# A chain of eight mixer and expert layers on one core: absolute weights of two rounds paired on GpSimd, and the third loop in three lagged stages over three images

## The chip, the cores and the metric

The kernel runs on one core of a Trainium2 chip. The metric is the device time of one execution in microseconds (us), as the median of several runs. One execution was also recorded by the hardware profiler; all rows below are from it.

## The reference, cut to what matters

The input is eight images of 32 x 32 positions with 128 channels (1024 tokens of 128 values an image). Six layers follow one another, each added to its own input:

```
x = x + L0(_gn(x))      # retention: qk = (q k^T) * mask; qk /= clip(sum|qk|, 1, 50000); out = qk v; norm; gelu; Wo
x = x + L1(_gn(x))      # quantized 3x3 convolution
t = t + L2_attn(_ln(t)) # gated windowed sum
t = t + L2_ffn(_ln(t))  # 16 experts, top 2, scatter and gather of rows
t = t + L3_attn(_ln(t)) # windows of 32 tokens, 4 heads of 32, rolled by 16
t = t + L3_ffn(_ln(t))  # graph attention over 524288 edges gates 4 experts
```

Two pieces matter here. In L0, eight heads have a full 1024 x 1024 table of weights an image; the division by `sum|qk|` needs the absolute value of every weight, and the sum over keys. In L3_attn, each image goes through: the sum of its two weighted expert rows, a LayerNorm, three projections, four heads of 32 x 32 softmax, the product with the values, an output projection, another LayerNorm, and 16 features a token for the graph layer.

## The kernel before, in words

Five engines (TensorE = PE, VectorE = DVE, ScalarE = ACT, GpSimd = POOL, SyncE = SP, which issues most DMAs) run a list of instructions each, in the order of the code, and wait for each other with semaphores. No planner is in it: the order in the code is the order on the engine.

**The first loop (L0 and L1).** `retention` on each engine goes through 32 rounds an image. A round handles four heads against 128 keys and 512 queries: 4 PE matmuls make scores (L959), DVE multiplies them by the mask out of PSUM (L1990, four 128x512 operations), ACT takes their absolute values (L1567, four `Abs` of 128x512 into `a_slots[r % 2]`), PE multiplies the masked weights with the values (`mix`, L971) and, one round later, sums the absolute values over the keys by 4 matmuls with a table of ones (`norm`, L982). Eight rounds (one pass) add up in bank 5; `take_sums` on DVE (L1903) then forms the divisor. The lagged work of the image behind and the image ahead (`beside`) is put between the rounds: projections, rotations, part norms, the convolution. GpSimd has only that side work: rotations (`rotate_add`, L795), `part_rest` (L800), `divide` (L805) and `scale_rows` (L809), the last two on the values that ACT's L1503 has made. The loop is unrolled for image 0, for image 7 and the last tail; the six images between run in a hardware loop, one image a turn.

**The middle.** The second loop (L2_attn and routing), the sort of the pairs of token and expert on DVE (L2235) beside the expert stage (PE, ACT, and GpSimd's L874), and the placing of the rows.

**The third loop (L3_attn and the features).** Before the change every engine goes through one image after the other: GpSimd gathers 16 blocks of 128 expert rows (L891), DVE weights and adds them (L2306, L2307), PE transposes them (L1289), DVE adds the residual (L2312), LayerNorm `layer_norm` follows across PE, ACT and DVE (L1279, L1593 to L1599, L2028, L2035), then the projections (L1299 on PE, L1716 on ACT; values L1304, L2323), then for each of 8 blocks of 128 tokens `softmax_in` (L2331 to L2334 on DVE), four `Exp` on ACT (L1729), `softmax_out` (L2339, L2340), four transposes (L1328), a copy (L1723) and the product with the values (L1333); then the output projection (L1338, L2354), the second LayerNorm and the features (L1345, L2366). Between them lie the counting chunks of the graph layer: `spread_chunk` on DVE (L2283) and `count_chunk` on PE (L1266), nine an image.

After the loop come the edges and the experts of the graph layer. The change leaves them as they are but for one semaphore.

Of the kernel before, what the change touches and what calls it, by code (L numbers as in the profile page):

```python
# [20 lines left out]
ALU = mybir.AluOpType  # L21
# [3 lines left out]
P = 128  # L25
# [60 lines left out]
VECG, HEAD_OPS, TAIL_OPS, VEC2, VECB, VECC, VECF = 5, 7, 17, 12, 4, 22, 41  # L86
# [29 lines left out]
def build(nc, t_in, out_fm):  # L116
    ctx = ExitStack()
    with ctx:
# [132 lines left out]
        absolute = sem("absolute")  # L251
        norms = sem("norms")
# [55 lines left out]
        def norm_halves(b, k):  # L308

            return b * (2 * LN) + (2 * k + (IMAGES - 1) * 2 * LN if k >= LN else 2 * k)  # L310
# [73 lines left out]
        w4_in = sem("w4_in")  # L384
# [68 lines left out]
        x_next = L2["h0"][:, 0:L]  # L453
        zeros = L1["p"][:, 0:HALF]
# [83 lines left out]
        def _(sp):  # L538
# [174 lines left out]
            def store_last(b):  # L713
                sp.wait_ge(ln_done, norm_halves(b, 3) + 2)
# [8 lines left out]

            for dst, name in ((m1, "m1"), (m2, "m2")):
                sp.dma_start(dst, t_in[name]).then_inc(w2_in, 16)
            sp.dma_start(x_next, image(last_dram, 0)).then_inc(x2_in, 16)
            with sp.Fori(0, IMAGES - 1) as b:
                sp.wait_ge(ln_src, b * 2 + (IMAGES + 1))
                sp.dma_start(x_next, image(last_dram, b + 1)).then_inc(x2_in, 16)
                store_last(b)  # L730
            store_last(IMAGES - 1)
# [7 lines left out]
            sp.dma_start(rlast, src_dram[LAST_SRC:LAST_SRC + 1, :].broadcast_to([P, VALS])).then_inc(w4_in, 16)  # L739
            sp.dma_start(select_in, t_in["select12"]).then_inc(w4_in, 16)  # L740
# [38 lines left out]
        def _(pool):  # L779
# [31 lines left out]
            def retention(b, attend, head, tail):  # L811
                if tail:
                    divide(b - 1, 3)
                    scale_rows(b - 1, 2)
                if head:
                    rotate_add(b + 1, 0, 0)
                if head:
                    rotate_add(b + 1, 0, 1)
                if attend:
                    divide(b, 0)  # L820
                if tail:
                    scale_rows(b - 1, 3)
                if head:
                    part_rest(b + 1, 0, 0)
                    part_rest(b + 1, 0, 1)
                if head:
                    rotate_add(b + 1, 1, 0)
                if attend:
                    divide(b, 1)
                    scale_rows(b, 0)  # L830
                if head:
                    rotate_add(b + 1, 1, 1)
                    part_rest(b + 1, 1, 0)
                if head:
                    part_rest(b + 1, 1, 1)
                if attend:
                    divide(b, 2)
                    scale_rows(b, 1)
# [40 lines left out]
            pool.wait_ge(cnt_step, 1)  # L879
            pool.partition_all_reduce(counts_max[:], counts[:], P, bass.bass_isa.ReduceOp.max).then_inc(cnt_step, 1)  # L880


            pool.wait_ge(x2_in, 16 * IMAGES + 16)
            with pool.Fori(0, IMAGES) as b:
                pool.tensor_copy(rows_now, pair_row[:, bass.ds(b, 1), :].rearrange("p a j -> p (a j)"))\
                    .then_inc(rows_copied, 1)
                pool.wait_ge(rows_copied, b + (IMAGES + 1))
                pool.wait_ge(ln_src, b * 2 + (IMAGES - 1))
                take_wait(place_step, 0, b * 2 + 2 * IMAGES)
# [3 lines left out]
                pool.wait_ge(made_in, b * (16 * PAIRS) + 16 * PAIRS)  # L893
                take_wait(place_step, 0, b * 2 + (2 * IMAGES + 1))
# [28 lines left out]
        def _(pe):  # L923
# [52 lines left out]
            def norm(b, r):  # L976
                ps, a = divmod(r, BLOCKS)
                if a == 0:
                    since(pe, sum_step, b * (4 * PASSES) + (4 * ps - 3))
                pe.wait_ge(absolute, b * UNITS + (r + 1) * PER_GROUP)  # L980
                for j in range(PER_GROUP):
                    last = pe.matmul(banks[ROWS * j:ROWS * (j + 1), 5, :], ones[:, 0:ROWS],  # L982
                                     a_slots[r % 2][:, j, :], start=(a == 0), stop=(a == BLOCKS - 1))
# [117 lines left out]
            def retention(b, attend, head, tail, fresh=False):  # L1101
                for r in range(ROUNDS):
# [7 lines left out]
                    if attend and r:  # L1110
# [1608 lines left out]
```

## Time and profile before

| what | value |
|---|---|
| median of 3 runs | 4443.7 us (4438.24 to 4447.79) |
| profiled execution, its own time | 4442.6 us |
| its span, first to last instruction | 4440.8 us |
| mean granted TensorE clock | 0.815 |
| PE / DVE / ACT / POOL busy | 3094.5 / 2726.1 / 1705.9 / 1462.2 us |

The span is all but 1.8 us of the execution's time. Busy times are sums over the whole program, which has stages with different limits; what a change in one stage is worth has to be read from that stage. A granted clock of 1.00 is 2.4 GHz and 0.50 is 1.2 GHz.

### The profile page before, as it was taken

The page shows a single profiled execution, that of the slowest core. Times are in us where ns is not written, and L with a number is a line of the kernel's source. Part 1 is how long each engine was busy: PE and PEld are TensorE (multiplying, and loading weights), DVE is VectorE, ACT ScalarE, POOL GpSimd, SP SyncE. Part 2 cuts the span into 40 slices and gives each one's busy share as a digit, 9 for nine tenths or more (in the row PEclk, how much of TensorE's full clock was granted, in tenths as well). Part 3 has the DMA queues.
Part 4 walks back from the last instruction along what each step waited for, and adds up shares of the span by engine and source line. Part 5 has one row for each costly group of instructions (what it writes and reads, how often), then busy time and mean ns, then how long its engine had stood idle before and what let it go on. Part 6 is the DMA issues. An engine that isn't in the chain of part 4 may idle for free.

```text
span 4440.8 us, 50144 instructions
## 1 busy us (share of the span) xinstructions
PE 3094.5 (70%) x13839; PEld 1480.8 (33%) x13839; DVE 2726.1 (61%) x3869; ACT 1705.9 (38%) x3327; POOL 1462.2 (33%) x1280
## 2 busy tenths in 40 slices
PE   1898899889846637660467667657778768667647
PEld 0222222222212226550244444423334334333322
DVE  2677787777737779999455555503534434444467
ACT  0687787777845625450234343321111111000000
POOL 0111121111003459991312211055344354455500
PEclk9999999999976659995566666678889889888878
DMA  6544334441311127761011000111111010000014
GB/s 211 138 129 120 74 89 119 126 125 40 90 58 60 68 87 227 219 203 47 24 35 36 27 25 25 31 39 25 26 22 22 19 20 22 12 4 4 4 47 180
DMA packets 247333, 319.22 MB, mean 72 GB/s; under 512 B 52300, under 2 KB 183436, under 8 KB 246680
## 3 DMA queue, kind: packets, MB, share of 16 engines
q1 hardware_dynamic: 217496, 296.77, 22.0%
q0 software_dynamic: 29696, 20.97, 3.0%
q14 instruction: 100, 0.82, 0.1%
q8 instruction: 41, 0.67, 0.1%
HBM read 170.95 MB, written 146.67 MB: 72 GB/s over the span
## 4 chain that ended last, share of the span: by engine, by line
PE 27%; another core or an unknown queue 14%; issue 11%; DVE 11%; POOL 6%; ACT 2%; DMA 2%; DVEq 0%; SPq 0%; POOLq 0%; ACTq 0%
PE banks L1388 10%; POOL arena L874 5%; PE banks L1266 2%; PE banks L1379 2%; PE banks L1328 2%; PE banks L1373 1%; DVE arena L2054 1%; PE banks L1279 1%; DVE arena L2283 1%; DVE arena L2331 1%; DVE mx L2333 1%; POOL sorted_dram L861 1%; PE banks L1299 1%; DVE arena L2340 1%
## 5 line engine op out<-in xcount | busy, mean ns | idle before, releaser
L1388 PE MATMUL banks<-arena 128*128 128x512 f32 (+1 forms) x1920 | 791.3, 560 | 171.8 <-DVE arena L2433 114.7
L2433 DVE TENSOR_TENSOR arena<-arena,banks 128x1280 f32<-128x1280 f32 x320 | 465.9, 1485 | 651.0 <-remote 393.9
L1388 PEld LDWEIGHTS banks<-arena 128*128 128x128 f32 x1920 | 388.5, 204 | 634.5 <-issue 494.3
L1990 DVE TENSOR_TENSOR keys<-banks,arena 128x512 f32<-128x512 f32 x512 | 317.8, 683 | 116.2 <-PE banks L959 76.6
L1990 DVE TENSOR_TENSOR arena<-banks,arena 128x512 f32<-128x512 f32 x512 | 317.9, 682 | 90.0 <-PE banks L959 68.8
L783 POOL TENSOR_TENSOR pool_spare<-pool_spare 128x1 f32<-128x1 f32 x54 | 14.8, 274 | 1083.8 <-DVE edges_now L2398 639.0
L906 POOL DMA_INDIRECT arena<-src_dram,edges_now x336 | 318.1, 947 | 105.8 <-issue 105.6
L906 POOL DMA_INDIRECT arena<-dst_dram,edges_now x336 | 317.8, 946 | 102.5 <-issue 102.5
L874 POOL TENSOR_TENSOR arena<-arena 128x256 f32<-128x256 f32 x144 | 339.0, 2388 | 20.1 <-ACT arena L1700 19.9
L1567 ACT ACTIVATE arena<-arena 128x512 f32<-128x512 f32 x512 | 286.2, 620 | 149.2 <-PE banks L982 82.0
L2235 DVE TENSOR_TENSOR keys<-keys 128x2048 f32<-128x2048 f32 x132 | 340.2, 2617 | 2.3
L959 PE MATMUL banks<-arena 96*128 96x512 bf16 x1024 | 291.5, 399 | 50.0 <-DVE arena L1990 40.8
L1567 ACT ACTIVATE keys<-keys 128x512 f32<-128x512 f32 x512 | 279.8, 618 | 91.1 <-PE banks L982 88.6
L1379 PE MATMUL banks<-arena 128*128 128x512 f32 x256 | 151.2, 683 | 201.1 <-ACT arena L1753 190.6
L1758 ACT ACTIVATE keys<-banks,mb 128x512 f32<-128x512 f32 x64 | 44.0, 687 | 554.1 <-remote 333.7
L805 POOL TENSOR_TENSOR work<-work,keys 128x512 f32<-128x512 f32 x32 | 41.0, 1282 | 550.0 <-ACT keys L1503 550.0
L959 PEld LDWEIGHTS banks<-arena 96*128 96x128 bf16 x1024 | 81.8, 99 | 363.9 <-DVE arena L1990 142.1
L1753 ACT ACTIVATE arena<-banks,mb 128x512 f32<-128x512 f32 x128 | 86.5, 687 | 241.4 <-PE banks L1373 105.2
L1242 PE MATMUL banks<-arena 128*128 128x128 f32 x584 | 104.1, 302 | 95.7 <-POOL arena L874 95.7
L1745 ACT ACTIVATE arena<-arena 128x64 f32<-128x64 f32 x21 | 5.4, 257 | 427.8 <-DVE arena L2418 427.6
L1593 ACT ACTIVATE work<-work 128x512 f32<-128x512 f32 x32 | 20.2, 631 | 371.8 <-DVE work L2028 367.4
L982 PE MATMUL banks<-keys,ones 128*32 128x512 f32 x1024 | 146.5, 643 | 23.3 <-ACT keys L1567 23.3
(391 smaller groups left out, 5752.1 us busy)
## 6 DMA issues: line engine op xcount, KB each, us to landing
sorted_dram<-zeros SPq DMA_DIRECT2D x8, 8192.0 KB, 26.8
arena<-in_w SPq DMA_DIRECT2D x150, 384.0 KB, 4.0
arena<-parts_dram SPq DMA_DIRECT2D x192, 128.0 KB, 4.9
experts_dram<-keys SPq DMA_DIRECT2D x64, 256.0 KB
keys<-experts_dram SPq DMA_DIRECT2D x8, 2048.0 KB, 8.5
parts_dram<-nodes SPq DMA_DIRECT2D x16, 768.0 KB, 3.3
slot_out_dram<-arena SPq DMA_DIRECT2D x40, 256.0 KB, 4.4
arena<-sorted_dram SPq DMA_DIRECT2D x150, 64.0 KB, 3.3
```

The source lines that it names most:

```text
L874: pool.tensor_tensor(slot_hid[:, j % RING], slot_silu[:, j % RING], slot_up[:, j % RING], ALU.mult)\
L906: pool.indirect_dma_start(to[:, s, t, :], None, table[:, :], bass.IndirectOffsetOnAxis(edges_now[:, s, n, t:t + 1].bitcast(U32), 0)).then_ ...
L959: pe.matmul(banks[:, j, :], k_st[0:STACK, head, a * P:(a + 1) * P], q_st[0:STACK, head, halves(qh)], start=True, stop=True).then_inc(score ...
L982: last = pe.matmul(banks[ROWS * j:ROWS * (j + 1), 5, :], ones[:, 0:ROWS], a_slots[r % 2][:, j, :], start=(a == 0), stop=(a == BLOCKS - 1))
L1242: last = pe.matmul(banks[:, 4 + j % 2, 0:C], slot_hid[:, j % RING, n * P:(n + 1) * P], staged[:, j, 2 * HIDDEN + n * C:2 * HIDDEN + (n + 1 ...
L1266: last = pe.matmul(banks[:, bank, 0:NB], count_low[:, r, :, t], count_high[:, r, :, t], start=start and t == 0, stop=stop and t == CHUNK - ...
L1379: pe.matmul(banks[:, 6 + i % 2, :], m2[:, e, c, :], mh[:, 2 * (i % 2) + c, :], start=(c == 0), stop=(c == CHUNKS - 1)).then_inc(m_out, 1)
L1388: last = pe.matmul(banks[:, bank, 0:part.shape[1]], ohl[:, s, t, :], part, start=False, stop=False, skip_group_check=True)
L1567: act.activation(a_slots[r % 2][:, j, :], p_slots[r % 2][:, j, :], ACT.Abs).then_inc(absolute, 1)
L1990: dve.tensor_tensor(p_slots[r % 2][:, j, :], banks[:, j, :], table[:, PER_GROUP * g + j, at:at + HALF], ALU.mult).then_inc(masked, 1)
L2235: dve.tensor_tensor(vo[:, t], vi[:, 0], vi[:, 1], ALU.max if t else ALU.min).then_inc(sort_step, 1)
L2433: dve.tensor_tensor(rh[:, t % RH], oha[:, s, t:t + 1, :].broadcast_to([P, VALS, NB]), vals[:, t, :].unsqueeze(2).broadcast_to([P, VALS, NB ...
```

## The change

Two parts.

**First loop.** GpSimd gets `add_pairs(b, r)`: for each odd round r, four additions `a_slots[1] += a_slots[0]` of 128x512, each after ACT's `Abs` of the odd round. PE's `norm` runs only for odd rounds (64 matmuls an image in place of 128) and waits for the four additions. ACT's `Abs` of an even round waits for the additions of the pair before (they have read `a_slots[0]`), that of an odd round for the `norm` of the pair before. GpSimd's side work keeps its order, but is tied to rounds (2, 6, 10, 12, 18, 22, 26) and stands between the additions.

**Third loop.** `window_turn` handles three images at once: image b + 1 enters (gathered rows, residual, first LayerNorm, projections), image b attends (8 steps of softmax), image b - 1 leaves (output projection, second LayerNorm, features). Two turns are unrolled ahead, six run as a hardware loop of three iterations with two turns each, two are unrolled behind. The weighting and adding of the gathered rows goes from DVE to GpSimd (`gather_made`), and the first gather goes ahead of the all-reduce that follows the sort. The similarity of four heads becomes four matmuls over 128 rows with a zero-padded `q_of` into one bank, for which ACT writes q in 8 copies of 32 partitions in place of 2 of 128.

```diff
+            def add_pairs(b, r):
+                for j in range(PER_GROUP):
+                    pool.wait_ge(absolute, b * UNITS + r * PER_GROUP + (j + 1))
+                    pool.tensor_tensor(a_slots[1][:, j, :], a_slots[1][:, j, :], a_slots[0][:, j, :], ALU.add).then_inc(paired, 1)
...
+            def retention(b, attend, head, tail):
+                for r in range(ROUNDS):
+                    if attend and r % 2:
+                        add_pairs(b, r)
+                    beside(b, r, attend, head, tail)
...
             def norm(b, r):
                 ps, a = divmod(r, BLOCKS)
-                if a == 0:
+                if a == 1:
                     since(pe, sum_step, b * (4 * PASSES) + (4 * ps - 3))
-                pe.wait_ge(absolute, b * UNITS + (r + 1) * PER_GROUP)
+                pe.wait_ge(paired, b * (UNITS // 2) + (r // 2 + 1) * PER_GROUP)
...
-                    if attend and r:
+                    if attend and r and r % 2 == 0:
                         norm(b, r - 1)
...
-                            since(act, norms, b * ROUNDS + (r - 1))
+                            if r % 2:
+                                since(act, norms, b * (ROUNDS // 2) + r // 2)
+                            else:
+                                since(act, paired, b * (UNITS // 2) + (r // 2 - 1) * PER_GROUP + j + 1)
...
+            def gather_made(m):
...
+                pool.tensor_tensor(made, made, weight.unsqueeze(2).broadcast_to([P, PAIRS, C]), ALU.mult).then_inc(made_summed, 1)
+                pool.wait_ge(made_summed, m * 2 + 1)
+                pool.tensor_tensor(made[:, 0:BLOCKS], made[:, 0:BLOCKS], made[:, BLOCKS:PAIRS], ALU.add)\
+                    .then_inc(made_summed, 1)
...
+            gather_made(0)
+            pool.wait_ge(cnt_step, 1)
+            pool.partition_all_reduce(counts_max[:], counts[:], P, bass.bass_isa.ReduceOp.max).then_inc(cnt_step, 1)
...
+            def window_turn(b, s, leave, attend, enter, chained):
...
+                for k in range(BLOCKS):
+                    if k and attend:
+                        softmax_out(go, b, k - 1)
+                    if k == 0 and leave:
+                        softmax_out(go, b - 1, BLOCKS - 1)
+                    if attend:
+                        softmax_in(go, b, k)
+                    if enter:
+                        if k == 0:
+                            enter_x(go, b + 1, 1 - s)
+                        if k == 1:
+                            center(enter_halves(b + 1), 6, x_entered[1 - s], xc_entered)
+                        if k == 4:
+                            dve.wait_ge(ln_centered, enter_halves(b + 1) + 2)
+                            normalise(enter_halves(b + 1), xc_entered, xc_entered, sq_entered)
+                    if leave:
+                        if k == 0:
+                            take_counts(b - 1)
+                        if k == 2:
+                            leave_x(go, b - 1)
+                        if k == 4:
+                            center_leave(leave_halves(b - 1))
+                        if k == 6:
+                            dve.wait_ge(ln_centered, leave_halves(b - 1) + 2)
+                            normalise(leave_halves(b - 1), xn, xc, rs)
+                    if attend:
+                        for n in COUNT_AT[k]:
+                            spread_next(go, b, n)
+                if enter:
+                    take_values(b + 1, 1 - s)
+                if leave:
+                    take_features(go, b - 1)
```

GpSimd's list in the first loop, for image 0, before the change (L795 rotates, L800 is `part_rest`, L805 divides, L809 scales the rows):

```order
L795 TENSOR_TENSOR keys<-keys 128x512 x2
L805 TENSOR_TENSOR work<-work,keys 128x512
L800 TENSOR_TENSOR keys<-keys,nodes 128x1024
L800 TENSOR_TENSOR nodes<-keys,nodes 128x1024
L795 TENSOR_TENSOR keys<-keys 128x512
L805 TENSOR_TENSOR work<-work,keys 128x512
L809 TENSOR_TENSOR work<-work 128x512
```

The same place after the change (L843 is the pair addition, L824 rotates, L829 is `part_rest`, L834 divides, L838 scales):

```order
L843 TENSOR_TENSOR keys<-keys,arena 128x512 x12
L824 TENSOR_TENSOR keys<-keys 128x512
L843 TENSOR_TENSOR keys<-keys,arena 128x512 x8
L824 TENSOR_TENSOR keys<-keys 128x512
L834 TENSOR_TENSOR work<-work,keys 128x512
L829 TENSOR_TENSOR keys<-keys,nodes 128x1024
L843 TENSOR_TENSOR keys<-keys,arena 128x512 x4
L829 TENSOR_TENSOR nodes<-keys,nodes 128x1024
L843 TENSOR_TENSOR keys<-keys,arena 128x512 x12
```

The side work has kept its order, and the pair additions now stand between its parts: a `divide` that waits for ACT holds up the additions behind it.

PE's list at the start of image 0's rounds, before (L959 scores, L971 mix, L982 norm):

```order
L959 MATMUL banks<-arena 128x512 x4
L971 MATMUL banks<-arena 32x512 x4
L982 MATMUL banks<-keys,ones 32x512 x4
L959 MATMUL banks<-arena 128x512 x4
L941 MATMUL banks<-keys,wqk 128x512
L971 MATMUL banks<-keys,arena 32x512 x4
L982 MATMUL banks<-arena,ones 32x512 x4
```

And after (L1013 scores, L1025 mix, L1036 norm):

```order
L1013 MATMUL banks<-arena 128x512 x4
L1025 MATMUL banks<-arena 32x512 x4
L1036 MATMUL banks<-keys,ones 32x512 x4
L1013 MATMUL banks<-arena 128x512 x4
L995 MATMUL banks<-keys,wqk 128x512
L1025 MATMUL banks<-keys,arena 32x512 x4
L1013 MATMUL banks<-arena 128x512 x4
```

The `norm` behind the even rounds' mix is gone; the one that is left reads `a_slots[1]` (keys) alone.

PE's list in the third loop after the change, in the unrolled turn in which image 0 attends and image 1 enters (L1333 transposes gathered rows, L1320 counts, L1388 transposes weights, L1380 is the similarity, L1340 a mean of the LayerNorm, L1399 the product with the values):

```order
L1333 MATMUL banks<-ident,arena 128x128 x8
L1320 MATMUL banks<-arena 128x64 x16
L1388 MATMUL banks<-ident,arena 128x128 x4
L1380 MATMUL banks<-arena 128x128 x4
L1340 MATMUL banks<-arena,mean_all 128x512 x2
L1320 MATMUL banks<-arena 128x64 x16
L1399 MATMUL banks<-arena 32x128 x4
L1388 MATMUL banks<-ident,arena 128x128 x4
L1380 MATMUL banks<-arena 128x128 x4
```

Before, the eight steps of the softmax stood alone between the projections and the output projection; now the LayerNorms, transposes and counting chunks of two other images stand between them.

## Rows read from the trace of the kernel before

**Rows 1.** Windows of the first and third loop: stretch, length, busy (count), PEclk, DMA, GB/s.
```profile
143.30:1238.70 1095.40, 986.51 (x5701) 294.38 (x5699) 845.90 (x1446) 862.53 (x1418) 171.96 (x117) 0.94 0.38 104
2143.00:2875.40 732.40, 511.49 (x2976) 337.78 (x2976) 402.20 (x664) 284.14 (x769) 128.69 (x134) 0.63 0.09 28
```

**Rows 2.** Timeline of DVE at round 1 of images 0, 1 and 6.
```profile
148.08 0.81 DVE L1884 TENSOR_SCALAR keys<-keys,small 128x1024 f32<-128x1024 f32 x1
...
265.68 0.81 DVE L1884 TENSOR_SCALAR keys<-keys,small 128x1024 f32<-128x1024 f32 x1
...
972.28 0.81 DVE L1884 TENSOR_SCALAR keys<-keys,small 128x1024 f32<-128x1024 f32 x1
```

**Rows 3.** Timeline of PE over one round of the first loop, and after a pause.
```profile
583.43 1.04 PE L982 MATMUL banks<-arena,ones 128*32 128x512 f32 x8
584.40 1.04 PE L959 MATMUL banks<-arena 96*128 96x512 bf16 x4
585.37 1.06 PE L971 MATMUL banks<-arena 128*32 128x512 f32 x8
586.25 1.04 PE L982 MATMUL banks<-keys,ones 128*32 128x512 f32 x8
...
594.79 1.93 PE L982 MATMUL banks<-keys,ones 128*32 128x512 f32 x8 [2.71 <-ACT keys L1567]
```

**Rows 4.** Timeline of PE at a loop turn's first rounds, and its last norm.
```profile
542.99 1.07 PE L982 MATMUL banks<-keys,ones 128*32 128x512 f32 x8
...
555.41 1.04 PE L982 MATMUL banks<-keys,ones 128*32 128x512 f32 x8
...
1237.68 1.06 PE L982 MATMUL banks<-keys,ones 128*32 128x512 f32 x8 [0.65 <-ACT keys L1567]
```

**Rows 5.** Timeline of ACT in the first loop.
```profile
546.49 0.63 ACT L1567 ACTIVATE arena<-arena 128x512 f32<-128x512 f32 x1 [3.95 <-issue]
...
584.54 2.19 ACT L1567 ACTIVATE arena<-arena 128x512 f32<-128x512 f32 x4 [1.45 <-PE banks L982]
...
591.62 1.04 ACT L1485 ACTIVATE nodes<-keys 128x1024 bf16<-128x1024 f32 x1
```

**Rows 6.** Timeline of POOL in the first loop.
```profile
591.36 1.28 POOL L805 TENSOR_TENSOR work<-work,keys 128x512 f32<-128x512 f32 x1 [9.50 <-ACT keys L1503]
...
593.82 2.15 POOL L800 TENSOR_TENSOR keys<-keys,nodes 128x1024 f32<-128x1024 f32 x1
```

**Rows 7.** Timeline of DVE at round 25, around the side work.
```profile
505.78 0.69 DVE L1903 SCALAR_TENSOR_TENSOR keys<-arena,banks 128x512 f32<-128x512 f32 x1 [0.84 <-PE banks L982]
...
511.65 1.88 DVE L1990 TENSOR_TENSOR arena<-banks,arena 128x512 f32<-128x512 f32 x3
```

**Rows 8.** Timeline of DVE in the softmax of the third loop.
```profile
2542.68 0.17 DVE L2334 TENSOR_SCALAR mx<-mx 128x4 f32<-128x4 f32 x1
...
2544.57 0.18 DVE L2339 RECIPROCAL mx<-mx 128x4 f32<-128x4 f32 x1 [0.20 <-ACT arena L1729]
...
2546.68 0.69 DVE L2331 SCALAR_TENSOR_TENSOR arena<-banks,arena 128x512 f32<-128x512 f32 x1 [1.21 <-PE banks L1328]
...
2548.43 0.69 DVE L2340 TENSOR_TENSOR arena<-arena,mx 128x512 f32<-128x512 f32 x1
```

**Rows 9.** Lines by form, four images of the third loop: busy, mean ns | idle before.
```profile
L1345 PE MATMUL banks<-wgat,work 128*128 128x16 f32 x64 | 14.0, 370 | 0.0
L1304 PE MATMUL banks<-wqkv,arena 128*128 128x128 f32 x64 | 7.8, 275 | 0.0
```

**Rows 10.** Timeline of DVE and POOL at the first gathered image.
```profile
2143.04 2.29 DVE L2306 TENSOR_TENSOR arena<-arena 128x2048 f32<-128x2048 f32 x1 [22.72 <-DMA arena<-slot_out_dram,arena]
...
2143.05 2.34 POOL L783 TENSOR_TENSOR pool_spare<-pool_spare 128x1 f32<-128x1 f32 x1 [1.78 <-DMA arena<-slot_out_dram,arena]
```

**Rows 11.** Sources L2235 and L874: ns min/median/max, first and last start.
```profile
L2235 DVE TENSOR_TENSOR keys<-keys x132: 2284/2698/2818, 1696.4 to 2101.1; 128x2048 f32<-128x2048 f32 x132
...
L874 POOL TENSOR_TENSOR arena<-arena x144: 728/2767/8321, 1661.5 to 2007.9; 128x256 f32<-128x256 f32 x144
```

More of the change, by code:

```diff
@@ L813, in retention @@
                     divide(b - 1, 3)
                     scale_rows(b - 1, 2)
-                if head:
+                if r == 6 and head:
                     rotate_add(b + 1, 0, 0)
[L817 to L824, printed above, removed]
-                    part_rest(b + 1, 0, 1)
@@ L826, in retention @@
[L826 to L831, printed above, removed]
+                if r == 10:
+                    if head:
+                        rotate_add(b + 1, 0, 1)
+                    if attend:
+                        divide(b, 0)
+                    if tail:
+                        scale_rows(b - 1, 3)
+                    if head:
+                        part_rest(b + 1, 0, 0)
@@ new lines, in var_enter, with mean_leave @@
+            def var_enter(m):
+                for h in range(HALVES):
+                    pe.wait_ge(ln_squared, enter_halves(m) + (h + 1))
+                    pe.matmul(banks[:, 6 + h, :], mean_all[:], sq_entered[:, halves(h)], start=True, stop=True).then_inc(ln_var, 1)
+            def mean_leave(b):
+                pe.wait_ge(ln_src, left(b))
+                for h in range(HALVES):
+                    pe.matmul(leaving(h), mean_all[:], x[:, halves(h)], start=True, stop=True).then_inc(ln_mean, 1)
@@ new lines, in project_back, with features @@
+            def project_back(b):
+                pe.wait_ge(pv_copied, b * 2 + 2)
+                since(pe, gat_ready, b)
+                for h in range(HALVES):
+                    pe.matmul(leaving(h), wout[:], xs[:, h, :], start=True, stop=True).then_inc(wout_mm, 1)
+            def features(b):
+                pe.wait_ge(ln_done, leave_halves(b) + 2)
+                for k in range(BLOCKS):
+                    last = pe.matmul(banks[:, 1, k * GF:(k + 1) * GF], xn[:, k * P:(k + 1) * P], wgat[:],
@@ L1350, in _ @@
+            window_turn(-1, 1, False, False, True)
+            window_turn(0, 0, False, True, True)
+            with pe.Fori(0, IMAGES // 2 - 1) as pair:
+                for s in range(2):
+                    window_turn(pair * 2 + (s + 1), 1 - s, True, True, True)
+            window_turn(IMAGES - 1, 1, True, True, False)
+            window_turn(IMAGES, 0, True, False, False)
             pe.wait_ge(bound_step, 1)
@@ new lines, in _ @@
+            before = window_turn(-1, 1, False, False, True, VECF) - VECF
+            before = window_turn(0, 0, False, True, True, before)
+            with dve.Fori(0, IMAGES // 2 - 1) as pair:
+                for s in range(2):
+                    assert window_turn(pair * 2 + (s + 1), 1 - s, True, True, True, before - VECF) == before
+            before = window_turn(IMAGES - 1, 1, True, True, False, before - VECF)
+            window_turn(IMAGES, 0, True, False, False, before - VECF)
+            dve.wait_ge(gat_ready, IMAGES)
@@ L2379, in _ @@
+            dve.wait_ge(cnt_taken, IMAGES)
+            settle()
             go = once
```

478 lines of the change are left out of this document (273 added, 205 removed).

## The prediction

> **What bounds the kernel now.** I read first the busy time of each engine in stretches, because the change touches two stages with nothing in common; then the timelines of each engine inside them.
>
> In the first loop PE is busy for 986.5 of 1095.4 us at a clock of 0.94, with DVE and ACT near 850 and GpSimd at 172 [rows 1]. PE sets the pace there. In the third loop nobody does: 732.4 us, of which PE is busy 511 at a clock of 0.63, DVE 402, ACT 284 [rows 1]; the engines wait for each other in turn. So a change of order can win much there, while in the first loop only work taken from PE can, and only if nothing else becomes longer than PE's list.
>
> The first loop image by image: image 0 takes 265.68 - 148.08 = 117.6 us, a full turn (972.28 - 265.68) / 5 = 141.3 [rows 2]; image 7 ends at 1238.7 [rows 4], which is 1238.7 - (972.28 + 141.3) = 125.
>
> **First loop: what is taken away.** A norm costs PE 584.40 - 583.43 = 0.97 us, a score 0.97, a mix 0.88 [rows 3]. Sixteen norms an image go: 15.5 us of a full turn's 141.3. If PE stays the bound, the loop gains 16 x 0.97 x 8 = 124 us.
>
> **First loop: the new ring.** Before, an `Abs` waited for a norm one round back and GpSimd was in nobody's way. Now norm -> `Abs` of the next odd round -> four GpSimd additions -> norm is closed: the `Abs` of an odd round waits until the norm has read `a_slots[1]`, the norm until GpSimd has written it. One `Abs` is 0.63 [rows 5]. GpSimd starts `divide` and `scale_rows`, two-input operations of 128x512 like the addition, at 591.36 and is through at 593.82: 1.23 each [rows 6]. Four additions, each behind its own `Abs`, take 4 x 1.23 + 0.1 = 5.0. With 1.0 for the norm and 0.3 of semaphores an ordinary pair of rounds takes 7.0, below the 8.8 (141.3 / 16) of now.
>
> But GpSimd's side work stands in the same list, and `divide` waits for ACT. From the end of a round's `Abs` group (584.54 + 2.19 = 586.73) to the start of `divide` (591.36) lie 4.63 us of ACT work [rows 5, 6]. Round 2's side work (likewise 18 and 26) stands ahead of round 3's additions, so the pair that ends there takes: 0.66 to the last `Abs` + 4.63 + 2.46 for divide and scale + 5.0 for the additions = 12.8. In round 10 `part_rest` follows behind ACT's part, which ends at 592.66 [rows 5], and costs 2.15 more [rows 6]: 14.9. Rounds 12 and 22 wait for a part alone: 0.66 + 1.04 + 0.17 + 2.15 + 5.0 = 9.0. The pair at the turn's start takes 555.41 - 542.99 = 12.4 now [rows 4], mostly ACT's start, and keeps it. Sum of a turn: 3 x 12.8 + 14.9 + 2 x 9.0 + 12.4 + 9 x 7.0 = 146.7.
>
> Three smaller terms. DVE has 511.65 - 505.78 = 5.9 us of side work at round 25 [rows 7], which delays the `Abs` of that pair beyond the ring: +2.5. After a pause PE's norm group took 1.93 instead of 0.97 [rows 3], at half clock; five long waits a turn, +0.9 each: +4.5. PE's own long side pieces, which now meet the ring at random, +4 (an estimate between 0 and 8). A full turn becomes 157.7, +16.4; six of them +98. Image 0 has no `divide` in round 2, so a ring of 133.4, +4 for these terms: +19. Image 7 has no `part` work ahead: 135 + 6.5, 141.7 against 125: +17. **First loop: +134.** Both ends: with none of the small terms the turns are at +5.4 (+32), image 0 at +16, image 7 at +10, together +58; with half of them +97, the lower end that I use. Upwards, if each pair's additions are held up once by DVE for the 0.41 us that DVE loses to a GpSimd operation [rows 11], 16 x 8 x 0.41 = 52 come on top: +186.
>
> **Third loop: what moves.** DVE is busy 402.2 / 8 = 50.3 us an image of 91.6 [rows 1]. The weighting (2.29, [rows 10]) and the add of half its size go to GpSimd, so 46.8 are left, with gaps between dependent instructions about 49. The first image's wait of 22.72 us [rows 10] goes, since the gather now runs beside the sort's tail.
>
> What DVE still waits for in a turn. `Exp` takes 2544.57 - 2542.85 = 1.72 [rows 8], softmax in and out 2549.12 - 2546.68 = 2.44 [rows 8]. In most of the eight steps a counting chunk (2.0) or a LayerNorm half lies behind `softmax_in` and covers the 1.72. Not covered are: step 0, 1.7 (similarity behind the transposes of the entering rows); step 1, 2.9 and step 2, 2.8 (PE's means, the output projection of the leaving image behind its last product); steps 3 and 4, 3.2 (ACT's logarithm and root with their table loads); step 7, 10.8: `Exp` 1.7, the q copies, eight instead of two at 0.63 [rows 5] = 5.0, the k projection 0.9, the features 1.8 before which nothing else is issued (half of L1345's 8 x 0.37, [rows 9], at full clock), the values 1.0 (half of 8 x 0.275, [rows 9]). Together 21.4: a turn of 49 + 21.4 = **70** at full clock. With every PE piece at half clock it is 88. Now the loop runs at 0.63 [rows 1]; a third more of PE's work per time should bring it to some 0.8: +3.
>
> GpSimd's multiplication and addition are some 3 x 2.15 = 6.4 us an image by [rows 6]. Against DVE they cost something: L2235 has a minimum of 2.28 us and a median of 2.70 while L874 runs beside it (1696 to 2008) [rows 11]. That is 0.41 a GpSimd operation whose shortest is 0.73, a share of 0.56: 0.56 x 6.4 adds +3. **A turn: 76** instead of 91.6.
>
> Here a rule speaks against the change. GpSimd's one-column L783 took 2.34 us, as long as DVE's L2306 that began with it [rows 10]: a small operation was held until the large one ended. The Trainium skill, "SBUF — State Buffer", section "SBUF: two separate sides", says why: DVE operations with two SBUF inputs and GpSimd share one port pair, locked for a whole instruction, and the loser blocks. The row in which GpSimd loses agrees; the one in which DVE loses (0.41 of 0.73) shows less than a full block. By the rule DVE would lose all 6.4 us a turn and not 3.6: 79, and rival 4 below would be the case.
>
> Sum of the third loop: DVE is free at 2143.04 - 22.72 = 2120.3 [rows 10]; memset, gathers and the first multiplication beside the sort's last operations cost it some 11 (27 x 0.41). Entering image 0 takes 30, turn 0 without a leaving image 64, six turns 456, turn 7 without an entering one 49, the last 27: an end at 2758 against 2875.4 [rows 1]. **Third loop: -117** (a turn of 69: -166; of 83: -68).
>
> Edits at nothing: the merged semaphore and the new order of SP's loads (the input image is wanted a turn later than it is loaded; if not, some 4 us once), and one bank in place of two for transposed weights (its wait lies within ACT's list, counted in the turn).
>
> **Sum.** 4442.6 + 134 - 117 = 4460, against a profiled run that lies 1.1 us under the median of the runs: 4460 to 4461. I say 4461.
>
> **The rivals.**
> 1. *The third loop wins more than the first loses* (faster). If PE comes to full clock in the turn, as it does in [rows 3], and GpSimd's operations fall into DVE's waits, a turn is 69 (-166); with the first loop at its lower end (+97) the time is 4374. It decides once a turn is below 73 or the ring below 155. For it: 41 us of waits an image to be had. Against it: the long step 7 and the clock of 0.63.
> 2. *The additions are hidden, PE stays the bound* (faster by much): -124 - 117, 4200. For it: GpSimd is busy only 172 of 1095 us. Against: the ring above, with 9.50 us of waiting ahead of a `divide` [rows 6].
> 3. *The two parts cancel* within 9 us: 4443.
> 4. *GpSimd and DVE hold each other up* (slower by more): DVE loses all of the 6.4 us, and GpSimd's two operations each start a DVE operation later, which lasts up to 2.34 [rows 10], so that the next image enters late: a turn of 76 + 3 + 2 x 2 = 83 (-68); in the first loop +186. That gives 4561. For it: [rows 10, 11]. Against it: DVE's commonest operation in the first loop, L1990, has one input in PSUM.
>
> **How the numbers follow.** Chances: forecast (net +9 to +60) 0.41, rival 1 0.33, rival 2 0.03, rival 3 0.11, rival 4 0.12. Two large terms of opposite sign leave a wide range: from rival 1 (4374) to short of rival 4, 4380 to 4540; the forecast alone is 4453 to 4505. A measurement of this kernel tells about 0.2% (9 us) from no change. Slower 0.41 + 0.12 = 0.53, same 0.11, faster 0.36.
>
> **What would show it.** The first loop must end near 1375 instead of 1239, with PE idle before the norms and the releaser a GpSimd addition; image starts 157 us apart; GpSimd busy some three quarters of the loop; the longest gaps between norms at rounds 2, 10, 18, 26. A loop that ends before 1239 refutes the ring. In the third loop the entering images must be 76 us apart, with DVE's longest wait at the end of a turn, ahead of the values (L2323's counterpart), and a clock near 0.8. What would make it wrong: a turn near 69 or a ring in which ACT's invert is ready before GpSimd comes to it, so that 4.63 is not paid.

## The result, and the profile after

The changed kernel takes 4543.35 us (median of 8 runs, 4523.2 to 4556.04) against 4445.74 for the kernel before (8 runs, 4438.24 to 4452.19): a ratio of 1.0218, with a 95% interval of 1.0199 to 1.0237. That is slower by 98 us; the forecast was 4461, in a range of 4380 to 4540. The profiled execution took 4535.75 us, 93 more than that of before.

The two stages, in the windows view (columns as in [rows 1]):

```profile
146.00:1391.00 1245.00, 936.04 (x4671) 258.69 (x4670) 892.07 (x1443) 891.63 (x1416) 825.63 (x629) 0.88 0.34 91
2378.00:2880.00 502.00, 388.51 (x2194) 299.37 (x2195) 289.94 (x462) 232.31 (x609) 127.99 (x104) 0.74 0.10 30
```

PE's busy time in the first loop has fallen by 50 us, GpSimd's has risen from 172 to 826, and the loop is 150 us longer: PE now stands idle for 309 us of it, before for 109. (Sixteen norms fewer an image were to take 124 us from PE; the granted clock was 0.88 here and 0.94 before.) Its last norm shows the end, and what it waited for (timeline of PE; against [rows 4]):

```profile
1389.58 1.93 PE L1036 MATMUL banks<-keys,ones 128*32 128x512 f32 x8 [4.96 <-POOL keys L843]
```

It ends at 1389.58 + 1.93 = 1391.5; 1391.5 - 1238.7 = +152.8 for the first loop. The images start as the timeline of DVE says, the counterpart of [rows 2]:

```profile
148.42 1.16 DVE L2037 TENSOR_SCALAR keys<-keys,small 128x1024 f32<-128x1024 f32 x1
...
286.69 1.75 DVE L2037 TENSOR_SCALAR keys<-keys,small 128x1024 f32<-128x1024 f32 x1
...
603.26 0.81 DVE L2037 TENSOR_SCALAR keys<-keys,small 128x1024 f32<-128x1024 f32 x1
...
763.74 0.81 DVE L2037 TENSOR_SCALAR keys<-keys,small 128x1024 f32<-128x1024 f32 x1
```

Image 0 takes 138.3 (forecast 137), a full turn 160.5 (forecast 157.7).

The sort's last operation starts at 2256.7 instead of 2101.1 and the third loop ends some 86 us later than before, at 2961 (DVE's L2494 starts at 2960.45) instead of 2875.4. From the sort's end the loop has become about 70 us shorter; -117 was forecast. Entering images are (2809.98 - 2377.99) / 5 = 86.4 us apart (DVE's L2459), not 76. The rest of the 93 us, some 7, lies behind the loop and is within the spread of the runs.

### The profile page after: what moved, and what is told of

Read it like the earlier page. It is cut to its first block, busy times and chain, and to the rows that moved or that the text cites. A ratio compares the mean times of both kernels' runs of the same rounds, so it can differ in the third digit from the quotient of the medians.

```text
span 4533.9 us, 48895 instructions
## 1 busy us (share of the span) xinstructions
PE 3069.0 (68%) x12815; PEld 1511.3 (33%) x12815; DVE 2769.9 (61%) x3838; ACT 1766.2 (39%) x3383; POOL 2196.2 (48%) x1809
## 4 chain that ended last, share of the span: by engine, by line
PE 26%; another core or an unknown queue 14%; issue 9%; DVE 9%; POOL 7%; ACT 3%; DMA 2%; SPq 0%; DVEq 0%; POOLq 0%; ACTq 0%
PE banks L1500 10%; POOL arena L918 4%; PE banks L1320 2%; PE banks L1491 2%; PE banks L1380 1%; PE banks L1485 1%; DVE arena L2423 1%; DVE arena L2193 1%; POOL sorted_dram L905 1%; ACT arena L1831 1%; POOL arena L931 1%; PE banks L1288 1%; PE banks L1388 1%; PE banks L1296 1%
## 5 line engine op out<-in xcount | busy, mean ns | idle before, releaser
L843 POOL TENSOR_TENSOR keys<-keys,arena 128x512 f32<-128x512 f32 x512 | 654.2, 1310 | 241.8 <-ACT keys L1682 241.8
L1682 ACT ACTIVATE arena<-arena 128x512 f32<-128x512 f32 x512 | 313.1, 628 | 276.6 <-POOL keys L843 144.5
L1013 PE MATMUL banks<-arena 96*128 96x512 bf16 x1024 | 317.9, 411 | 119.6 <-DVE arena L2143 108.8
L1036 PE MATMUL banks<-keys,ones 128*32 128x512 f32 x1024 | 156.4, 686 | 147.3 <-POOL keys L843 146.3
L1013 PEld LDWEIGHTS banks<-arena 96*128 96x128 bf16 x1024 | 84.6, 100 | 469.8 <-DVE arena L2143 251.4
L1860 ACT ACTIVATE arena<-arena,mx 128x128 f32<-128x128 f32 x256 | 99.6, 391 | 302.3 <-DVE mx L2436 277.0
L1320 PE MATMUL banks<-arena 128*128 128x64 bf16 x1152 | 152.3, 307 | 88.4 <-DVE arena L2423 79.8
L1320 PEld LDWEIGHTS banks<-arena 128*128 128x128 bf16 x1152 | 143.0, 148 | 115.0 <-DVE arena L2423 92.4
```

Of the source, the lines that this page charges most:

```text
L843: pool.tensor_tensor(a_slots[1][:, j, :], a_slots[1][:, j, :], a_slots[0][:, j, :], ALU.add).then_inc(paired, 1)
L1013: pe.matmul(banks[:, j, :], k_st[0:STACK, head, a * P:(a + 1) * P], q_st[0:STACK, head, halves(qh)], start=True, stop=True).then_inc(score ...
L1320: last = pe.matmul(out, count_low[:, r, :, t], count_high[:, r, :, t], start=start and t == 0, stop=stop and t == CHUNK - 1, skip_group_ch ...
L1682: act.activation(a_slots[r % 2][:, j, :], p_slots[r % 2][:, j, :], ACT.Abs).then_inc(absolute, 1)
```

## Why the first loop is slower: the ring

GpSimd's timeline through the rounds 1 to 3 of a full turn (L843 adds, L834 divides, L838 scales):

```profile
606.86 4.97 POOL L843 TENSOR_TENSOR keys<-keys,arena 128x512 f32<-128x512 f32 x4 [8.08 <-ACT keys L1682]
617.12 1.27 POOL L834 TENSOR_TENSOR work<-work,keys 128x512 f32<-128x512 f32 x1 [5.29 <-ACT keys L1615]
618.36 1.27 POOL L838 TENSOR_TENSOR work<-work 128x512 f32<-128x512 f32 x1
619.59 4.94 POOL L843 TENSOR_TENSOR keys<-keys,arena 128x512 f32<-128x512 f32 x4
```

And PE's norms of the rounds 1 to 11 and 17 to 27 of that turn (a norm stands for an odd round and ends its pair):

```profile
611.88 1.07 PE L1036 MATMUL banks<-keys,ones 128*32 128x512 f32 x8
...
624.59 1.94 PE L1036 MATMUL banks<-keys,ones 128*32 128x512 f32 x8 [4.30 <-POOL keys L843]
...
633.72 1.04 PE L1036 MATMUL banks<-keys,ones 128*32 128x512 f32 x8
...
641.09 1.04 PE L1036 MATMUL banks<-keys,ones 128*32 128x512 f32 x8
...
648.39 1.06 PE L1036 MATMUL banks<-keys,ones 128*32 128x512 f32 x8
...
663.15 1.93 PE L1036 MATMUL banks<-keys,ones 128*32 128x512 f32 x8 [9.40 <-POOL keys L843]
...
687.99 1.04 PE L1036 MATMUL banks<-keys,ones 128*32 128x512 f32 x8
...
699.41 1.06 PE L1036 MATMUL banks<-keys,ones 128*32 128x512 f32 x8 [1.05 <-POOL keys L843]
...
711.17 1.46 PE L1036 MATMUL banks<-keys,ones 128*32 128x512 f32 x8
...
718.45 1.07 PE L1036 MATMUL banks<-keys,ones 128*32 128x512 f32 x8 [0.21 <-POOL keys L843]
...
735.60 1.19 PE L1036 MATMUL banks<-keys,ones 128*32 128x512 f32 x8
...
744.74 1.06 PE L1036 MATMUL banks<-keys,ones 128*32 128x512 f32 x8 [1.17 <-POOL keys L843]
```

The pair with a `divide` at round 2 takes 624.59 - 611.88 = 12.7 (forecast 12.8), the one of round 10 takes 14.8 (14.9), ordinary ones 7.3 and 7.4 (7.0). But the pairs that end at rounds 19 and 27, also forecast at 12.8, take 11.4 and 9.1. Four additions take 4.9 to 5.0 (5.0), and GpSimd waits 5.29 for ACT's inversion ahead of the `divide` (4.63). The norm of 624.59 runs at half clock, 1.94 us at a granted 0.50, as the forecast's small term had it; only one other norm of the turn does in full (663.15), where the term had five.

Where the forecast is short: the nine pairs that it calls ordinary and prices at the ring's 7.0. Those that end at rounds 21 and 25 take 711.17 - 699.41 = 11.8 and 735.60 - 718.45 = 17.2. Such pairs were long before the change too, when there was no ring (timeline of PE of the kernel before, rounds 19 to 25 of a turn):

```profile
486.55 1.04 PE L982 MATMUL banks<-keys,ones 128*32 128x512 f32 x8
...
496.88 1.96 PE L982 MATMUL banks<-keys,ones 128*32 128x512 f32 x8
...
504.65 1.07 PE L982 MATMUL banks<-keys,ones 128*32 128x512 f32 x8
...
517.28 1.04 PE L982 MATMUL banks<-keys,ones 128*32 128x512 f32 x8
```

They took 10.3 for round 21 and 12.6 for round 25 (11.0 and 13.5 in the next turn). What is new at round 25 is in DVE's list (timeline of DVE, while GpSimd adds from 720.29 to 726.12):

```profile
719.59 0.69 DVE L2056 SCALAR_TENSOR_TENSOR keys<-arena,banks 128x512 f32<-128x512 f32 x1
720.31 1.81 DVE L2058 TENSOR_TENSOR keys<-keys,arena 128x512 f32<-128x512 f32 x1
722.04 0.14 DVE L2116 COPY small<-banks 128x1 f32<-128x1 f32 x1
722.22 1.04 DVE L2118 TENSOR_TENSOR small<-small 128x1 f32<-128x1 f32 x1
...
723.49 1.52 DVE L2120 TENSOR_SCALAR work<-work,small 128x1024 f32<-128x1024 f32 x1
725.04 1.64 DVE L2121 TENSOR_SCALAR work<-work 128x1024 f32<-128x1024 f32 x1
...
729.12 2.47 DVE L2143 TENSOR_TENSOR arena<-banks,arena 128x512 f32<-128x512 f32 x4
```

Before, L2058, L2118, L2120 and L2121 took 0.69, 0.16, 0.75 and 0.69 us. Each is now 0.8 to 1.1 us longer, somewhat less than one addition of 1.23: each seems to wait out the rest of an addition. The copy out of PSUM does not. From 719.59 to the next masking at 729.12 DVE needs 9.5 us, where it needed 5.9 before [rows 7]: 3.7 us more, about what the pair has grown by.

This agrees with the Trainium skill, "SBUF — State Buffer", section "SBUF: two separate sides": of a GpSimd operation and a DVE operation that has two SBUF inputs or runs in a 2-port mode, the one that starts first holds the shared pair of ports for its whole instruction. (That L2120 and L2121, with one tensor input each, run in such a mode is not shown here.) It agrees too that the masking, with one input in PSUM, keeps its 0.68 beside the additions, 0.67 to 0.69 over the whole loop.

## The experiments

The chips differ, and the kernel before took 4447 to 4469 us in the calls below; so ratios to it are compared, each with its 95% interval. Lines of a run that are shown have that run's own line numbers.

**The parts alone.** The first loop's part with the old third loop:

> The first loop's part alone, with the kernel before's third loop (one semaphore merged to make room). Theory: the parts add up, the ring costs 150 us: 4590 to 4605 where the kernel before takes 4445 to 4458. Rival (the parts worsen each other): below 4570.

Measured: 4606.25, ratio 1.034 (1.0304 to 1.0376). The third loop's part with the old first loop:

> The third loop's part alone, on the kernel before. Theory: the two parts add up, and the third loop is worth the 70 us by which it is shorter in the changed kernel, less some 8 us behind it: 4380, turns of 86 us. Rival (the third loop is worth what was forecast and something of the first loop's part takes it back): 4330.

Measured: 4405.7, ratio 0.9879 (0.9841 to 0.9918; the theory's 4380 is 0.985 of 4446, the rival's 4330 is 0.974), turns of 89.1. +3.40% and -1.21% make +2.19%, the change's own 2.18%: the parts add up, +151 and -54 us. So there are two opposite terms, as forecast, and the question is the size of each. One thing to keep in mind for the third loop: six profiled runs below and above have the same one, and in them it takes 701 to 720 us from the start of the sort's last operation (774 before, so 54 to 73 less), with turns of 85.9 to 89.1.

**Shorter rings.** With `divide` and `scale_rows` behind the additions:

```diff
-            def beside(b, r, attend, head, tail):
-                if r == 2 and tail:
+            def late(b, r, attend, head, tail):
+                if r == 3 and tail:
                     divide(b - 1, 3)
                     scale_rows(b - 1, 2)
...
                         add_pairs(b, r)
+                    late(b, r, attend, head, tail)
                     beside(b, r, attend, head, tail)
```

The divisions and scalings of rounds 10, 18 and 26 move to 11, 19 and 27 in the same way.

> The changed kernel, but divide and scale_rows stand behind the additions of the round and not ahead of them. Theory (ring): the 2.46 us of these two leave the ring at four places a turn, some 2 us each since they now lie beside norm and Abs; 8 us a turn, 4543 - 55 = 4488. Rival (the additions are slow because DVE holds GpSimd up, and the order does not matter): 4535 to 4550.

Measured: 4507.23, ratio 1.0101 (1.0047 to 1.0156), 52 us less than the change's ratio gives. The order on GpSimd does cost time, as the ring says. What remains of the loss is the larger part; that it lies with ACT's inversion, which stands ahead of the `Abs` on ACT in any case, is argued and not tested.

With half of the additions' columns (`a_slots[1][:, j, 0:256]`):

> The changed kernel, but GpSimd adds only 256 of the 512 columns of each head, so that half of the even rounds' sums is left out. PE's list stays as in the changed kernel (16 norms fewer than before). Theory (ring): each addition takes some 0.65 instead of 1.23, each pair 2.3 less, the ring falls to 110 us a turn, under PE's 126, and what is left are PE's waits at rounds 2, 10, 18 and 26; a turn of 130 to 138, 4543 - 8 x 26 = 4335, with 4300 to 4370 open. Rival (the norm's place in PE's list or the slower clock costs it, not the length of the additions): above 4450.

Measured: 4419.59, ratio 0.9913 (0.9879 to 0.9947). Four additions take 2.8 us now:

```profile
574.85 2.79 POOL L843 TENSOR_TENSOR keys<-keys,arena 128x256 f32<-128x256 f32 x4 [2.76 <-ACT keys L1682]
```

The length of the additions is thus most of the loss (1.0218 to 0.9913, 136 us), against the rival; what DVE loses beside them goes with it. But my number was 85 us too low: a turn is about 143, not 130 to 138. What I had taken for the ring's sum falls to 112 and for PE's list to 126, yet the turn is neither. Over four turns (windows view, from DVE's operation at round 1 of image 2 to that of image 6; the kernel before, then this run):

```profile
403.94:972.28 568.34, 506.97 (x2884) 153.15 (x2884) 436.18 (x750) 440.50 (x720) 94.65 (x64) 0.94 0.38 105
411.18:986.32 575.14, 465.12 (x2372) 136.71 (x2372) 445.91 (x750) 448.55 (x720) 281.60 (x320) 0.91 0.38 103
```

PE works 42 us less and the four turns are no shorter. So a turn follows neither PE's list nor the ring's sum, which speaks against PE's list as what set the pace before the change. I take it that each pair has a chain of its own, with too little slack between rounds to pay one pair's wait with the next pair's spare time; what paces a pair where no ring does is not shown.

With two heads of four by GpSimd, the others by PE in each round:

> The changed kernel, but GpSimd adds only two of the four heads; the other two are summed by PE for each round as before. Theory (ring): every pair loses 2 x 1.23 us of additions, the ring falls to about 107 us a turn, below PE's list of some 134, and PE is the bound again, with waits at the long pairs: a turn of 134 to 142, 4340 to 4390 in all. Rival (what costs is that GpSimd adds beside DVE and ACT at all, or that PE falls to half clock): half of the loss stays, 4450 to 4480.

Measured: 4471.46, ratio 1.0021 (0.9997 to 1.0045), where the rival's figure lay. But the run was not what I took it for. Timeline of PE, a norm of two heads and then one of four:

```profile
550.98 1.03 PE L1039 MATMUL banks<-arena,ones 128*32 128x512 f32 x4
...
555.77 1.04 PE L1039 MATMUL banks<-keys,ones 128*32 128x512 f32 x8
```

Two heads take as long as four, so PE saves nothing by this edit and its list is that of before; the waits for GpSimd at the long pairs come on top (a turn of 150). The run decides nothing between theory and rival; it is the half columns that speak against the rival.

With pairs only where the ring is short:

```diff
+        PAIRED = (5, 7, 9, 15, 17, 21, 29, 31)
...
-                    if attend and r % 2:
+                    if attend and r in PAIRED:
                         add_pairs(b, r)
...
```

> The changed kernel, but GpSimd pairs only the rounds ending at 5, 7, 9, 15, 17, 21, 29 and 31, where none of its divisions or part sums stands ahead of the additions; the other eight pairs go by two norms as in the kernel before. Theory (the loss is paid at the pairs whose ring holds ACT's inversion and GpSimd's side work; an ordinary ring of 7.0 fits under PE's 8 a pair): PE's list is 8 x 0.97 shorter than before, a turn of 134 to 139 against 141.3, the first loop 20 to 60 us shorter than in the kernel before: 4340 to 4385. Rival (each ring costs, since norm, Abs and additions follow each other with PE waiting at the head of its list): a turn of 145 or more, above 4420.

Measured: 4397.74, ratio 0.989 (0.9859 to 0.992), that is the third loop's part and nothing else. The same four turns as above:

```profile
408.23:970.97 562.74, 488.01 (x2628) 144.01 (x2628) 443.85 (x750) 444.46 (x720) 258.24 (x192) 0.93 0.39 105
```

A turn is 562.74 / 4 = 140.7 against 568.34 / 4 = 142.1 of the kernel before; image 0 is 5.4 us longer (123.0 against 117.6), and the loop ends 1.9 us earlier. The short pairs cost next to nothing, so nearly the whole loss lies in the other eight; but of the 7.8 us a turn that PE was to save only 1.4 come back. My theory had the loss right and the gain wrong: PE's busy time falls by 19 us over the four turns and the time by 5.6, so most of what is taken from PE turns into waits, of which there were some 14 us a turn already (986.5 busy of 1095 us, [rows 1]).

**The third loop.** Its turn in the changed kernel, by what DVE waits for (waits view from 2378 to 2880 us, some six turns: total, times, longest):

```profile
DVE arena L2484 <- PE banks L1371: 89.9, 11, 14.4
DVE arena L2181 <- PE banks L1340: 26.5, 8, 5.3
DVE work L2471 <- remote: 26.4, 5, 9.9
DVE arena L2459 <- PE banks L1333: 13.7, 10, 3.0
```

L2484 takes the values at the turn's end: 14.4 ahead of it where I had 10.8. L2471 adds the leaving image's residual: up to 9.9 where I had 2.8. And a piece of one turn, with GpSimd's multiplication beside it (timelines of DVE and POOL):

```profile
2575.83 1.89 DVE L2471 SCALAR_TENSOR_TENSOR work<-banks,bout,work 128x512 f32<-128x512 f32 x3 [9.92 <-remote]
2577.69 5.77 DVE L2423 TENSOR_TENSOR arena<-arena,keys 128x2048 bf16<-128x2048 bf16 x2
```
```profile
2576.02 3.61 POOL L936 TENSOR_TENSOR arena<-arena 128x2048 f32<-128x2048 f32 x1 [0.19 <-POOL pool_spare L812]
```

Two of L2423 take 2.06 elsewhere. Three things to part: the multiplication, the gathers, the end of the turn.

> The third loop's part alone; GpSimd weights and adds only 2 of 128 columns of the gathered rows of images 1 to 7 (the rest of them is left unweighted). Theory (GpSimd's multiplication holds a DVE operation with two SBUF inputs: L2423 takes 5.77 for two where it takes 2.06 elsewhere): 3.7 us a turn come back in the six turns that have it, 4405 - 22 = 4383. Rival (DVE's loss is covered by another wait later in the turn): 4400 to 4410.

Measured: 4369.69, ratio 0.9821 (0.979 to 0.9851), -26 us against the third loop's part by ratio, though the two intervals overlap a little. L2423's longest is 1.29 us, 3.87 in the changed kernel. Its operations take 137.9 us in all, 153.9 in the third loop's part alone: being held costs L2423 some 2.7 us in each of the six turns, where the forecast had 3 for all of DVE. (Turns go from 89.1 to 85.6 by DVE's entering operation at 2222.11 and 2649.91, but the same code varies by nearly as much.)

> The third loop's part alone; the gathers of images 1 to 7 are left out (their rows stay those of image 0, weighted again). Theory (while the gathers run, something that the profile calls remote holds ACT and DVE ahead of the leaving image's residual): that wait falls from 7 us to the 4.2 of the turn that has no gather, some 3 a turn, 4405 - 20 = 4385. Rival (it is the output projection): unchanged.

Measured: 4388.83, ratio 0.9854 (0.9819 to 0.9889), -11 us by ratio, turns of 86.5: by the time alone no difference is shown. The wait is. It is that for the output projection alone now, 4.2 to 4.9 us in each of the six turns, like this one:

```profile
2241.02 1.89 DVE L2453 SCALAR_TENSOR_TENSOR work<-banks,bout,work 128x512 f32<-128x512 f32 x3 [4.24 <-PE banks L1392]
```

With gathers it is 6.9 to 12.8 in five turns of the third loop's part, and 4.5 in the sixth, which has none beside it. So the gathers do hold something up; what that is worth in time is not clear of the noise. For the end of the turn:

> The third loop's part alone, with ACT's eight q copies in step 6 instead of step 7 (nothing left out). Theory (the last wait of a turn is the chain Exp, q copies, k projection, features, values in order): the 5.5 us of copies fall beside step 7 of the softmax, the 14.4 us wait at the turn's end falls to 9 or 10, eight times: 4405 - 35 = 4370. Rival (PE's features and projections at half clock set that wait): unchanged, 4400 to 4410.

Measured: 4411.73, ratio 0.9897 (0.9855 to 0.994): nothing. The copies now stand ahead of step 7's weights in ACT's list, and PE waits for these instead (timelines of ACT and PE):

```profile
2466.96 5.54 ACT L1812 ACTIVATE arena<-banks,bqk 32x512 f32<-32x512 f32 x8 [2.58 <-PE banks L1347]
```
```profile
2473.17 0.65 PE L1383 MATMUL banks<-arena 128*32 128x128 f32 x8 [3.42 <-ACT arena L1818]
```

What is left behind the copies is a chain in PE's list. In the changed kernel it makes up the end of the 14.4 above: the second half of the k projection 2.1, the features 3.4, then the values, all at half clock (timeline of PE; windows view, the granted clock 0.50 in the third column from the end):

```profile
2622.60 2.08 PE L1363 MATMUL banks<-arena,wqkv 128*128 128x512 f32 x2 [0.92 <-ACT arena L1831]
2624.47 3.44 PE L1412 MATMUL banks<-wgat,work 128*128 128x16 f32 x16
2627.74 3.76 PE L1371 MATMUL banks<-wqkv,arena 128*128 128x128 f32 x16
```
```profile
2622.60:2631.30 8.70, 8.70 (x35) 7.67 (x36) 0.69 (x1) 2.77 (x4) 0.00 (x0) 0.50 0.00 0
```

So the order was changed there, in PE's list (features ahead of the k projection, the next similarity ahead of the values) and in DVE's (the values taken behind the next turn's first `softmax_in`):

```diff
+                    if leave and k == 7:
+                        features(b - 1)
...
                 if enter:
+                    similarity(b + 1, 0)
                     project_values(b + 1)
-                    similarity(b + 1, 0)
...
+                    if k == 0 and attend:
+                        take_values(b, s)
...
-                if enter:
-                    take_values(b + 1, 1 - s)
```

> The third loop's part alone, with PE's features ahead of the k projection, the next similarity ahead of the values, and DVE's taking of the values behind the next turn's first softmax_in (nothing left out). Theory (the turn's last wait is a chain in PE's list at half clock: k projection 3.6, features 3.4, values 1.9 ahead of DVE): the features fall beside ACT's copies, and DVE waits for similarity in place of values; some 5 us a turn, 4405 - 35 = 4370. Rival (the chain goes by ACT's copies and Exp alone): 4400 to 4410.

Measured: 4355.63, ratio 0.979 (0.976 to 0.982): -40 us by ratio, turns of 82.7, shorter than in any run with the old order. This is the fastest version, 2.1% under the kernel before, with the old first loop.

Last, the gathers moved behind the leaving image's residual:

> The version with late values, but each gather waits until the leaving image's residual has been added, so that it runs in the second half of the turn (nothing left out). Theory (only that one wait is lengthened by the gathers, and they have time later in the turn): it falls from 7.5 to 11 us to 4.7 in five turns, some 20 us: 4356 - 20 = 4336, and the bursts of GpSimd's multiplication fall elsewhere. Rival (whatever waits for PE while the gathers run is held up): another wait grows instead, 4350 to 4360.

Measured: 4390.38, ratio 0.983 (0.98 to 0.986): no gain. The wait at the residual is 4.70 again, and another has taken its place (timelines of DVE, ACT and POOL):

```profile
2351.46 0.69 DVE L2416 SCALAR_TENSOR_TENSOR arena<-banks,arena 128x512 f32<-128x512 f32 x1 [10.51 <-remote]
```
```profile
2349.96 0.60 ACT L1820 ACTIVATE arena<-banks 128x512 f32<-128x512 f32 x1 [8.90 <-remote]
```
```profile
2348.31 0.94 POOL L917 DMA_INDIRECT arena<-slot_out_dram,arena  x1 [0.30 <-issue]
2351.06 0.19 POOL L811 TENSOR_TENSOR pool_spare<-pool_spare 128x1 f32<-128x1 f32 x1 [1.81 <-DMA arena<-slot_out_dram,arena]
```

DVE's `softmax_in` and ACT's copy of the weights, both readers of PE's results, go on only 2.2 and 0.7 us after the last gather has been issued (2348.31 + 0.94); PE's last recorded matmul before them ends at 2343.65. The rival holds: another reader of PE's results is held instead.

> The same, with the first loop's selective pairs (eight of sixteen). Theory (an ordinary ring and PE's two norms cost the same, turns of 140.7 against 141.3): 0 to 10 us below the run without pairs. Rival (PE's shorter list shows once nothing else moves): 30 us or more below it.

Measured: 4405.09, ratio 0.9846 (0.9816 to 0.9877): selective pairs give nothing here either.

## Why the prediction was wrong, step by step

The sign of each part was right, and so was the ring as the cause of the first loop's loss. The sum came out 82 us too low, because a term in each part was mis-sized, and both misses went the same way.

- **"A turn: 76 instead of 91.6"** and so "Third loop: -117" failed. A turn took 86 to 89, and the part was worth -54 alone. By the waits: the chain at the end of a turn is 14.4 + 1.0 in place of 10.8 (whose terms add up to 10.4). Behind ACT's copies, half of the k projection, the features and half of the values take 2.1, 3.4 and 1.9 us, at a granted clock of 0.50 (2622.60 to 2631.30), where I had 0.9, 1.8 and 1.0 at full clock, with +3 for the whole turn. The residual's wait is 5.5 to 9.9 in the turns with gathers, in place of 2.8, of which 4.2 to 4.9 is the projection and the rest comes with the gathers; the waits at steps 0 and 1 (L2459, L2181) are some 7 in place of 4.6. The clock was 0.74 in place of 0.8. The term for GpSimd's lock (+3) was about right: 2.7.
- **"First loop: +134"** was the right mechanism, mis-sized: +151. The step that failed is "9 x 7.0", with "+2.5" and "+4" behind it: it gives every pair without GpSimd's side work the ring's 7.0, though some of these pairs took 10 to 13 us before the change. In the turn from 600.70 to 761.18 these nine take 85 us where 63 + 2.5 + 4 stood. The other seven take 75 where 83.7 + 4.5 stood: 12.7 and 14.8 as forecast, but 11.4 and 9.1 in place of 12.8, and half clock in two norms and not five. So it is in part luck, two misses of opposite sign, that a turn came within 3 us of its forecast.
- **Rival 4's mechanism** (DVE and GpSimd hold each other up) was seen in both loops: 2.7 us a turn in the third, where I gave it 7 beyond the forecast, and 3.7 us a turn at round 25 in the first. Over eight images that is at most some 30 us, an estimate, of the 52 that I gave it. DVE's busy time in the first loop rose by 46 us (845.90 to 892.07); that more of it lengthens a pair is not shown.
- **Rival 2** (saving PE's 15.5 us a turn) is refuted beyond its ring: where pairs are short, PE's saving was worth 1.4 us of 7.8, and with half of the additions' columns nothing. "PE sets the pace there" does not fit these runs. The sum did not use it, but what sets the pace there stays open.
- The misses, 17 us on one part and some 47 to 63 on the other, are large against the net of two parts of opposite sign. The range ended at 4540, short of rival 4's 4561, and so 3 us short of the time.

## What to carry to other kernels

Helping the busiest engine is worth nothing if the helper joins a ring in which that engine then waits, and the busiest engine need not set the pace: with half of the additions' columns PE had 42 us less work over four turns, and they were no shorter. Add up the ring pair by pair, with what stands ahead in each list, and set each pair's ring against what that same pair took before, not against an average. When several images are lagged against each other, look for the chain at the border of a turn and price it at the clock of an engine that has just been waiting. Two independent edits are worth trying apart: here one of them was a gain of 1.2% (2.1% after a reorder) hidden under a loss of 3.4%.

## What the runs showed of the hardware that I had not expected

- A norm of two heads (4 passes into two strips of 32 columns) took 1.03 us, as long as one of four heads (1.04).
- DVE operations from SBUF to SBUF were stretched beside a GpSimd operation: L2423 (two inputs) took at most 3.87 us with the multiplication of 3.61 beside it, 1.29 without it; two `tensor_scalar` of one tensor took 1.52 and 1.64 us beside additions, 0.75 and 0.69 before.
- While 16 indirect gathers of GpSimd were under way, readers of PE's results on ACT and DVE were held for up to 8 us beyond PE's recorded end (2343.65 to 2351.46 in the run above) and went on around the end of the gathers. The profile names no releaser ("remote"). It was there before the change too, ahead of the second half of the values: in the seven images with gathers beside it DVE starts 1.3 to 2.4 us after PE's recorded end, in the eighth, which has none, 0.04 us after it (timeline of DVE of the kernel before, the second half in the first image and both halves in the eighth):

```profile
2171.42 0.69 DVE L2323 TENSOR_TENSOR arena<-banks,bv 128x512 f32<-128x512 f32 x1 [2.45 <-remote]
...
2813.34 1.51 DVE L2323 TENSOR_TENSOR arena<-banks,bv 128x512 f32<-128x512 f32 x2 [5.97 <-PE banks L1304]
```

That the wait comes with the gathers is shown by the runs without them and with them moved, and by that eighth image; by what they hold PE, its semaphores or its readers, stays open.
